# Values and projections of batch pairs 6 and 7, and quarter 0's gate projections, as jobs beside steps 0 to 10

**Profile.** How to read it: one execution, slowest core, us unless ns; L and a number is a source line. 1 busy time by engine, 2 the same in 40 slices (tenths; PEclk the granted TensorE clock), 3 DMA queues, 4 the chain that set the end, 5 groups by cost and what they waited for, 6 DMA issues and landing times.

```text
span 513.7 us, 5089 instructions
## 1 busy us (share of the span) xinstructions
PE 390.4 (76%) x1484; PEld 218.3 (42%) x1484; DVE 402.6 (78%) x481; ACT 339.3 (66%) x604; POOL 366.5 (71%) x288
## 2 busy tenths in 40 slices
PE   4999898783798958996976798886647776665753
PEld 1336575551354524562542355543323442332422
DVE  2341565227999999999899998999999999889644
ACT  1125543247867887776888868896986776897253
POOL 3005650007888899979998999989889999979501
PEclk9999999686798978998696799987997797887977
DMA  8980000019100035500002460000047000000000
GB/s 313 172 157 1 1 1 2 0 35 385 76 1 1 6 122 167 201 0 4 0 1 91 184 217 0 12 17 0 9 181 274 29 16 9 1 1 0 0 24 24
DMA packets 11612, 35.11 MB, mean 68 GB/s; under 512 B 2384, under 2 KB 6272, under 8 KB 11360
## 3 DMA queue, kind: packets, MB, share of 16 engines
q1 hardware_dynamic: 11184, 33.99, 20.9%
q10 hardware_dynamic: 400, 0.79, 0.4%
HBM read 33.40 MB, written 1.38 MB: 68 GB/s over the span
## 4 chain that ended last, share of the span: by engine, by line
POOL 23%; DVE 19%; PE 15%; issue 11%; ACT 4%; DVEq 0%; POOLq 0%; ACTq 0%
POOL big L470 10%; DVE PS L1316 10%; POOL big L476 8%; PE PS L822 6%; PE PS L598 5%; DVE big L1331 2%; PE PS L748 2%; DVE big L1325 1%; ACT PS L1006 1%; DVE PS L1322 1%; DVE big L1410 1%; POOL big L514 1%; DVE big L1414 1%; ACT big L1045 1%; PE PS L802 1%
## 5 line engine op out<-in xcount | busy, mean ns | idle before, releaser
L822 PE MATMUL PS<-big,eighth 128*128 128x384 f32 x384 | 170.3, 583 | 67.2 <-POOL big L476 66.8
L1316 DVE TENSOR_TENSOR_SCAN PS<-PS,big 128x768 f32<-128x768 f32 x96 | 168.5, 1755 | 9.0 <-ACT PS L1006 6.7
L470 POOL TENSOR_TENSOR big<-big,bc 128x768 f32<-128x768 f32 x96 | 174.5, 1829 | 0.8 <-DMA bc<-bc_rows 0.8
L822 PEld LDWEIGHTS PS<-big,eighth 128*128 128x128 f32 x384 | 82.5, 225 | 140.0 <-POOL big L476 86.8
L1006 ACT ACTIVATE PS<-big,Aneg 128x384 f32<-128x384 f32 x192 | 103.7, 572 | 36.8 <-DVE big L1331 23.4
L476 POOL TENSOR_TENSOR big<-big,bc 128x768 f32<-128x768 f32 x60 | 108.7, 1812 | 25.2 <-DVE big L1325 25.0
L1015 ACT ACTIVATE big<-big,guard,Ahalf 128x380 f32<-128x380 f32 x192 | 122.3, 690 | 0.0
L1325 DVE SCALAR_TENSOR_TENSOR big<-big,PS 128x768 f32<-128x768 f32 x60 | 57.0, 950 | 5.8 <-ACT big L1015 0.5
L435 POOL TENSOR_TENSOR big<-bc,cst_sb 96x1536 f32<-96x1536 f32 x8 | 22.0, 2753 | 42.6 <-ACT bc L916 32.3
L598 PE MATMUL PS<-big,w_in_sb 96*128 96x384 f32 x96 | 37.6, 528 | 5.0 <-DVE big L1277 5.0
L598 PE MATMUL PS<-big 128*64 128x34 f32 (+3 forms) x400 | 41.2, 280 | 0.0
(11 more groups left out here) (158 smaller groups left out, 465.1 us busy)
## 6 DMA issues: line engine op xcount, KB each, us to landing
bc<-bc_rows SPq DMA_DIRECT2D x32, 768.0 KB, 4.4
bc<-in_x_cols_dram SPq DMA_DIRECT2D x3, 512.0 KB, 6.6
bc<-in_x_cols_dram SPq DMA_DIRECT2D x1, 1536.0 KB, 8.6
big<-in_f_in_dram SPq DMA_DIRECT2D x1, 768.0 KB, 10.8
out_dram<-h SPq DMA_DIRECT2D x4, 192.0 KB, 2.0
bc<-in_cw_dram ACTq DMA_DIRECT2D x1, 576.0 KB, 5.7
h<-in_bo_dram SPq DMA_DIRECT2D x3, 192.0 KB, 15.9
w_in_sb<-in_w_in_dram SPq DMA_DIRECT2D x1, 576.0 KB, 15.8
```

The lines of the kernel that those rows point to most:

```text
L470: P.tensor_tensor(pair(vR[:, g % VRING]), part(du, q, m).unsqueeze(1).broadcast_to([128, PAIR, QT]), rows_of(g, 0), ALU.mult).then_inc(sem ...
L822: ins = pe.matmul(y_sum, eighth[:, :], vR[:, g % VRING, QT * e:QT * (e + 1)], start=False, stop=True, skip_group_check=True)
L1316: V.tensor_tensor_scan(h_, h_, vR[:, g % VRING], 0.0, ALU.mult, ALU.add).then_inc(sem("scan_done"), 1)
```

**Old kernel.**

| | before |
|---|---|
| time, median of 3 runs | 516.97 us (515.38 to 520.09) |
| the profiled execution, its own time | 515.47 us |
| its span, first to last instruction | 513.7 us |
| PE, DVE, ACT, POOL busy | 390.4, 402.6, 339.3, 366.5 us |
| TensorE clock granted, mean of the span | 0.877 |
| first scan of the steps starts | 120.13 us |

**Task.**

```python
# 1: attention over the 64 image tokens (12 heads of 16), then the text tokens appended
t = conv16x16(x) + conv_b                       # 64 tokens of 192
q, k, v = t @ wq.T + bq, t @ wk.T + bk, t @ wv.T + bv
attn = softmax(q @ k.T * 16 ** -0.5)            # per batch and head
h = concatenate([(attn @ v) @ wo.T + bo, txt])
# 2: a selective scan (16 states for each of 384 channels)
xi, res = split(layernorm(h) @ W_in)
xc = silu(causal_conv4(xi) + conv_b)
delta, Bm, Cm = split(xc @ W_x);  delta = softplus(delta @ W_dt + b_dt)
y = selective_scan(xc, delta, A, Bm, Cm, D) * silu(res)
h = h + y @ W_out
# 3: a gated feed-forward layer with quantized weights and activations
h = h + ffn(layernorm(h))
```

**Change tried.** The front's rounds now carry only pairs 0 to 5 (`WHOLE` = 6) past the exponential. Pairs 6 and 7 still get scores and exponentials in rounds 6 and 7. The rest of their way is a set of jobs beside steps 1 to 10: `tp` (two jobs of three transposes), `vo` (values), `to` (turn), `pj` (project), with `pt` and `at` on ACT and `so` and `ab` on DVE between them. Their exponentials have places of their own in SBUF, since they are read late. Quarter 0's gate projections `z` leave the front too: their products are at step 0, the tanh at step 1, the silu at steps 1 and 2. What is left of quarter 0 moves forward in the rounds: on ACT `first_tap(0, 2)` goes to the head of round 7, `tanh_first`, the table load, `x_out` and the softplus to round 8; on DVE `silu_first` and `conv(0, 2)` go ahead of `softmax_out` and `add_bo`; `x_proj` becomes the first PE work of round 8. The counting of extra ACT work (`SCALAR_WORK`) includes the new pieces.

```diff
+WHOLE = 6
+for p, steps in {6: (1, 2, 3, 4, 5, 6, 7, 8), 7: (3, 4, 5, 6, 7, 8, 9, 10)}.items():
+    AT.update({("%s%d" % (name, p), 0): g for name, g in zip(("tp", "pt", "vo", "so", "to", "at", "pj", "ab"), steps)})
+
+AT.update({(name, 0): g for name, g in dict(z0=0, z1=0, z2=0, tz0=1, tz1=1, tz2=1, zs0=1, zs1=2, zs2=2).items()})
...
-JOBS = [("turn", 0, 0), ("turn", 0, 1), ("xi", 0, 0), ("xi", 0, 1), ("xi", 0, 2), ("z", 0, 0), ("z", 0, 1), ("z", 0, 2),
-        ("x", 0, 0), ("dt", 0, 0), ("dt", 0, 1), ("dt", 0, 2)]
+JOBS = [("turn", 0, 0), ("turn", 0, 1), ("xi", 0, 0), ("xi", 0, 1), ("xi", 0, 2), ("x", 0, 0), ("dt", 0, 0), ("dt", 0, 1), ("dt", 0, 2)]
...
                 elif BANK_OF[key] == 5:
-                    pe.wait_ge(sem("h_sb"), PAIRS)
+                    pe.wait_ge(sem("h_sb"), WHOLE)
...
+            def turn_prob_job(p):
+                pe.wait_ge(sem("p_ready"), p + 1)
+                for m in range(2):
+                    o_ = begin("tp", 0, 2 * p + m)
+                    for g in range(3):
+                        c = 384 * m + 128 * g
+                        ins = pe.transpose(o_[:, 128 * g:128 * g + 128], prob(p)[:, c:c + 128], ident)
+                    done(ins, "tp")
...
+                for p in range(WHOLE, PAIRS):
+                    if due("pj%d" % p, g):
+                        project_job(p)
+                    if due("to%d" % p, g):
+                        turn_out_job(p)
+                    if due("vo%d" % p, g):
+                        values_job(p)
+                    if due("tp%d" % p, g):
+                        turn_prob_job(p)
...
+            def prob_out(p):
+                if p >= WHOLE + 2:
+                    job_here(act, "vo", 0, p - 2)
+                else:
+                    act.wait_ge(sem("o_ps"), p - 1)
+                for m in range(2):
+                    job_here(act, "tp", 0, 2 * p + m)
+                    A.activation(pT[:, p % 2, 3 * m:3 * m + 3].rearrange("p g q -> p (g q)"),
+                                 job_bank("tp", 0, 2 * p + m)[:, 0:384], ACT.Copy).then_inc(sem("left_tp"), 1)
...
+                if i == 7:
+                    first_tap(0, 2)
                 if i == 8:
                     tanh_first()
+                    A.activation(warm[:, 0:1], v128[:, 0:1], ACT.Softplus)
+                    x_out(0)
...
+                for p in range(WHOLE, PAIRS):
+                    if due("so%d" % p, g):
+                        softmax_out_job(p)
+                    if due("ab%d" % p, g):
+                        add_bo_job(p)
...
+                if i == 8:
+                    silu_first()
+                if 0 <= i - 2 < WHOLE:
                     softmax_out(i - 2)
-                if 0 <= i - 3 < PAIRS:
+                if i == 7:
+                    conv(0, 2)
+                if 0 <= i - 3 < WHOLE:
                     add_bo(i - 3)
```

More of the change, by code:

```diff
@@ L95, in due @@
     return [q for q in range(NQ) if AT.get((name, q)) == g]
-SCALAR_WORK = dict(xn=3, turned=2, tap0=1, tap1=1, tap2=1, tu0=1, tu1=1, tu2=1, tz0=1, tz1=1, tz2=1, x_out=1, sp=6,
+SCALAR_WORK = dict(xn=3, turned=2, tap0=1, tap1=1, tap2=1, tu0=1, tu1=1, tu2=1, tz0=1, tz1=1, tz2=1, x_out=1, sp=6, **{k + str(p): 2 for k in ("pt", "at") for p in range(PAIRS)},
                    quant_in=3, q1_out=2, silu=5, square0=1, square1=1, square2=1, quant_out0=2,
@@ L662, in turn_prob @@
                 for g in range(6):
[L663 removed]
+                    ins = pe.transpose(bank(2, 2)[:, 128 * g:128 * g + 128], prob(p)[:, 128 * g:128 * g + 128],
                                        ident)
@@ L694, in project @@
                     pe.wait_ge(sem("h_sb"), p)
[L695 to L699, removed]
+                ins = whole_tiles(p, project_out)
                 ins.then_inc(sem("wo_ps"), 1)
@@ L811, in ffn_out, with values_job, turn_out_job, project_job @@
                 done(ins, "f2")
+            def turn_prob_job(p):
[6 more added lines that the diff above has]
+                    done(ins, "tp")
+            def values_job(p):
+                job_left(pe, "tp", 0, 2 * p + 1)
+                o_ = begin("vo", 0, p)
+                for b2 in range(2):
+                    for g in range(6):
+                        ins = mm(o_[64 * b2:64 * b2 + 64, 34 * g:34 * g + 34],
+                                 pT[:, p % 2, g, 64 * b2:64 * b2 + 64], vbd[:, 2 * p + b2, g, :], True, True)
+                done(ins, "vo")
+            def turn_out_job(p):
+                job_left(pe, "vo", 0, p)
+                o_ = begin("to", 0, p)
+                for m in range(2):
+                    ins = pe.transpose(o_[0:F, 128 * m:128 * m + 128], ao[:, p % 2, F * m:F * (m + 1)], ident)
+                done(ins, "to")
+            def project_job(p):
+                job_left(pe, "to", 0, p)
+                o_ = begin("pj", 0, p)
+                done(whole_tiles(p, o_), "pj")
             def sum_y(g):
@@ L887, in _ @@
                     turn(0)
-                if i == 7:
-                    in_proj("z", 0, 1)
                 if i == 8:
[L891 to L895, removed]
+                    for m in range(CT):
+                        dt_proj(0, m)
             for g in range(FIRST_STEP, LAST_STEP):
@@ L1148, in _ @@
                     first_tap(0, 1)
-                if i == 7:
-                    first_tap(0, 2)
-                    tanh_z(0, 0)
                 if i == 8:
[L1153 to L1156, removed]
-            A.activation(warm[:, 1:2], v128[:, 0:1], ACT.Exp)
+                    for m in range(CT):
+                        softplus(0, m)
+                    A.activation(warm[:, 1:2], v128[:, 0:1], ACT.Exp)
             for g in range(FIRST_STEP, 0):
@@ L1252, in add_bo, with add_bo_job @@
                     dve.wait_ge(sem("ld_txt"), 16 * LOADS["txt"])
-                here = tiles(p // 2, slice(1, 3) if p % 2 else slice(0, 1))
-                n = 2 if p % 2 else 1
-                V.tensor_tensor(here, project_out[:, 0:D * n].rearrange("p (i c) -> p i c", i=n), here, ALU.add
-                                ).then_inc(sem("h_sb"), 1)
+                added(p, project_out).then_inc(sem("h_sb"), 1)
+            def add_bo_job(p):
+                job_here(dve, "pj", 0, p)
+                added(p, job_bank("pj", 0, p)).then_inc(sem("left_pj"), 1)
             def spread_b(q):
-                dve.wait_ge(sem("h_sb"), (q + 1) * QB // 2)
+                p = 2 * q + 1
+                if p < WHOLE:
+                    dve.wait_ge(sem("h_sb"), p + 1)
+                else:
+                    job_left(dve, "pj", 0, p)
                 if q:
```

94 lines of the change are left out of this document (62 added, 32 removed), and 1 row of the table PE_JOBS.

**Forecast.** Bound by a chain of waits through PE, ACT and DVE, with room on PE in the first steps and on neither PE nor DVE in steps 3 to 8. 515.47 - 14.0 + 7.0 + 1.8 = 510.3 us; range 504 to 517.

**Outcome.** Run time went down by 1.1%.

Over 15 runs each the changed kernel takes 512.37 us (507.07 to 513.20), the kernel before 517.26 us (513.51 to 520.09). The ratio is 0.9892, with a 95% interval of 0.9861 to 0.9922: 1.1% faster, which is 5.6 us (the two medians are 4.9 us apart). The forecast was 510.3 us against 515.47, a gain of 5.2 us. The profiled execution of the changed kernel took 507.07 us and is the fastest of its 15; against the profiled execution of the kernel before, 515.47 us, it is 8.4 us shorter. Another execution, at 513.0 us, was profiled later, and the difference between the two is a part of the answer.

The account below looks back on a forecast made before the run.

Parts of the forecast that it names:

- The front, 14.0 us: In the front, the x projection starts 13.7 us earlier, at about 93 us; gain 13.7 to about 15, taken as 14.0.
- The gate silus, 0.8 and 1.0 on DVE in steps 1 and 2: Silus of quarter 0's gate projections, moved to steps 1 and 2, add 0.8 and 1.0 us to DVE.
- The bank wait and PE's chain: Steps 1 to 9: pair 6's second transposes wait for a silu's bank; scan 4 +2.2, PE +3.5, scan 9 +6.3 us.
- the 146 to 148 that were named as the sign of being right: Start of the scan of step 9, in us, if the forecast holds: 153.93 - 14 + 6.3 to 8.
- rival B: In the steps, job waits are shorter, leaving DVE's work: +2.3 to +3.6, 503.8 to 505.1 us; scan 9 before 144; chance 0.20.
- The sum of the steps, +7.0 and +1.8 for the clock: Loss in the steps: +7.0 us from added jobs and their waits, plus +1.8 us for PE's low clock.
- The clock, +1.8, between steps 1 and 8: After PE's wait at about 129 to 134 us, one or two stretches at clock 0.50, 3.6 us in all, cost +1.8.
- The +3.5 of ACT's queue: Steps 1 to 4: ACT waits for pair 6's second transposes, delaying the sum of step 3 on PE by 3.5 us.
- Behind step 10: Nothing of the change comes after step 10, so both traces should run alike there and the shift stays.
- D (half the gain): In the front, something the rows do not show holds the first step; 7 of 14 us come, 515.5 us; chance 0.12.
- C, the clock that takes the gain back: PE chain of steps 1 to 8 runs at low clock: 517.5 us at 18 us low, 519.5 at worst; chance 0.13.

**Why the prediction was right, point by point.**

- **The front, 14.0 us.** Right. 14.6 at scan 0, 13.95 once the 0.63 us of this execution's head start is taken off, and 13.8 at the second multiplication. Each joint came within 0.3 us. The reason given for the old delay was too narrow: PE's list, ACT's and the bank held it just as long.
- **The gate silus, 0.8 and 1.0 on DVE in steps 1 and 2.** Somewhat too large. In the changed kernel scan 2, behind the first of them, is 8.17 us after scan 0, before it was 7.95: 0.2 and not 0.8. Without pair jobs scan 4 is 1.2 us late, and scan 11 only 0.3.
- **The bank wait and PE's chain.** The mechanism is right, the size a little too large. ACT's wait of 4.46 us has the cause that was named, and DVE's waits at `softmax_out` and `add_bo` are there in steps 6 and 8. With the 14.6 us that scan 0 gained added to the changed kernel's times, pair 6's second transposes are at 133.4 (forecast 134.2), scan 4 at 137.2 (137.7), the sum of step 3 at 142.6 (142.8), the end of pair 6's projection at 159.1 (159.7), scan 9 at 159.4 (160.2). So scan 9 came at 144.83, ahead of the 146 to 148 that were named as the sign of being right, and behind the 144 that were the sign of rival B.
- **The sum of the steps, +7.0 and +1.8 for the clock.** Measured from scan 0 to scan 11 it is 47.01 - 41.07 = 5.9 us in the 507 us execution, 6.8 in the one of 513 us, with the clock in it. The forecast was 8.8, so the steps are what it had wrong by size: 1.1 in the chain above, and 1.8 by adding the clock on top.
- **The clock, +1.8, between steps 1 and 8.** The stretch is there, where it was forecast, and of the forecast length: PE came out of its wait of 4.62 us at 118.86 and ran at 0.50 until about 122.4 us, the three transposes 0.90 instead of 0.40 (six of them take 0.80 at full clock), the sum 2.56 instead of 1.29, 1.8 us more. But it did not add. A little later on PE come pair 7's transposes, and the second three of them need the bank that ACT's `turned` frees. ACT's own queue brought that only at the time when PE got there:

```profile
124.89 0.84 ACT L1006 ACTIVATE big<-PS 96x384 f32<-96x384 f32 x2
```

It ends at 125.73, and the three transposes start at about 126.1. At full clock PE would have waited here for ACT, and ACT would have been 0.5 us earlier, as its copy waits for the first transposes. By these rows at most 0.9 of the 1.8 us reached the chain (0.4 + 0.5); this is an estimate, no run took the stretch away alone. The +3.5 of ACT's queue and the +1.8 of the clock run side by side for the most part.
- **Behind step 10.** The forecast said that the traces run alike. From scan 11 to scan 95 the kernel before takes 315.47 us and the execution of 507 us 315.69, so they do; that of 513 us takes 319.42.
- **The number.** It was near in part by luck. It was added up for the profiled execution, 515.47 to 510.3 us, and the profiled execution of the changed kernel took 507.07: 3.2 us less: 0.6 of head start and 2.9 in the two terms of the steps, with small differences the other way. The 5.6 us of all runs are nearer to 5.2 for another reason. Both kernels have shorter and longer executions (before, 5 of 15 from 513.51 to 515.38 us and 10 from 516.97 to 520.09; changed, 3 from 507.07 to 508.88 and 12 from 511.38 to 513.20). Between the shorter ones the medians are 6.8 us apart, between the longer ones 6.5, and the changed kernel had more of the longer ones. Whether that is the change or chance isn't shown, and no longer execution of the kernel before was profiled.
- **The rivals.** B (the jobs hide) is out: 5.6 us for the pair jobs, with waits in view. D (half the gain) is out. C, the clock that takes the gain back, did not happen: behind the stretch of 3.5 us PE ran at full clock:

```profile
118.90:122.40 3.50, 3.50 (x9) 2.10 (x10) 2.99 (x3) 2.61 (x6) 3.50 (x3) 0.50 0.00 0
124.00:148.00 24.00, 22.03 (x116) 13.96 (x114) 19.38 (x22) 18.90 (x39) 18.13 (x14) 1.00 0.00 0
```

The first line holds the low stretch behind PE's wait. In the second PE went from one of the three banks to the next at clock 1.00, and it had no wait among the jobs: its 1.97 us of idle time all lie behind 146 us. So the rule of the Trainium skill (TensorE: Matmul & The Clock Gate, "A second HAM failure mode: psum-queue depth-cycling") was not put to the test in this chain, as the pauses between groups that it starts from did not come.

**What to carry to other kernels.**

Before work is moved out of a serial front into a loop, ask whether the front has idle time for it: here two attention pairs cost 0.8 to 1.7 us in the front, which had waits of its own, and 4.7 us in steps whose engines were full. When an instruction is late, read every queue and the buffer that it needs, begin with what its own row names, and test with one edit which of them holds it. Two delays on different engines that meet at one instruction don't add; only the longer one counts. A job that waits for its buffer in the order of a queue passes its wait on to everything behind it; moved by some steps it mostly waits somewhere else.

**What the runs showed of the hardware that I had not expected.**

The same program takes 507 or 513 us. The granted clock has a low stretch after PE's pauses in both, but ahead of step 24 it begins about 4 us later in the execution of 513 us (in that of 510.53 us it begins at the same place and lasts twice as long), and then lies ahead of a chain instead of ahead of a pause; that is 1.7 us at one place (8.56 against 10.25 us for two steps). The twelve profiled executions, of nine kernels that are all the same near this place, split there into the same two lengths, six and six, and each of the two lengths has its clock. A difference of 1% between two orders of such work can be this and no more, so the intervals between the scans were a better witness than the total.
